# The results of two more chunks read back and mixed on VectorE in a gated attention and mixture-of-experts layer

## The chip, the cores and the metric

The kernel runs on one core of a Trainium2 chip. The metric is device microseconds (us) from the start to the end of one execution. Engines are named as in the profile: PE is TensorE (PEld its weight loads), DVE is VectorE, ACT is ScalarE, POOL is GpSimd, SP is SyncE, which here only issues DMAs.

## The reference, cut to what matters

The input is 128 x 64 tokens of width 128. Each token attends over its own 16 heads of 8 values (with a causal mask over heads), and the result goes through a mixture of eight experts, of which a router picks two per token, and one shared expert.

```python
x = x + tanh(g_xattn) * attention(layernorm(x), ctx, ctx)
h = layernorm(x)
shared = (silu(h @ sw1) * (h @ sw3)) @ sw2
logits = h @ router_w.T + experts_bias
rw, sel = top_k(logits, 2); rw = softmax(rw)
moe = sum over the 2 chosen e of rw_e * (silu(h @ w1[e]) * (h @ w3[e])) @ w2[e]
x = x + tanh(g_ffn) * (moe + shared)
```

All is float32; layernorms have no learned scale.

## The kernel before, in words

**Chunks.** The 64 tiles of 128 tokens are cut into nine chunks, numbered here from 0 to 8 as in the code: chunks 0 and 8 have four tiles, the others eight. The "fifth and sixth" of the change are chunks 4 and 5.

**Attention of a chunk.** DVE forms the products of queries and keys by 16 diagonals (`qk`, lines 841 and 846), takes the softmax with ACT's exponential into the buffer `ex` (lines 850 to 862), and multiplies with the values (`pv`, line 873) into six buffers `pv`. PE adds the 16 products up in PSUM with an identity matrix (`SUM`, lines 1278 and 1280). DVE scales the sum (`att`, line 902) and adds the residual (`x1`, line 907).

**Second layernorm and routing.** Its moments come from ACT or DVE, POOL computes the power (`inv2`, line 721), ACT normalises (`ln2b`, line 1129), PE transposes (`turn`, line 1288) and forms logits, DVE picks the two experts and the slots (`top`, `pos`, `tab`), PE counts ranks (`rank`).

**Dispatch.** POOL writes each token's row with an indirect DMA into its expert's place in HBM, `rows_in` (`scatter`, line 746, 16 issues for a chunk of eight tiles). A *block* is 128 such rows of one expert; there are 142, taken in 72 pairs numbered 0 to 71. SP loads a block into one of 16 buffers `xr` (line 618) once the block sixteen earlier has been written out. PE transposes it (`tr`, line 1318), multiplies it with the first weights (`upR`, line 1352), ACT and DVE apply the gate (`sil` line 1216, `eo` line 1053), PE multiplies with the second weights (`down`, line 1385), ACT scales (`yr`, line 1237), and POOL writes the rows to `ybuf` in HBM in the order of the tokens (`post`, line 754, one indirect DMA a block). The shared expert works on 32 pairs of tiles (`upS` line 1334, `down`). Its result leaves PSUM as `xo`: on ACT (`scaled`, line 1228) for pairs of chunks 0 to 5, on DVE together with the residual (`shared`, line 1070) for chunks 6 to 8. The list `PLAIN` names these last chunks.

**Bringing both together.** For chunks 0 to 5, POOL adds the residual `x1` to `xo` by an accumulating DMA (`residual`, line 762), and later adds the two expert results from `ybuf` by two more (`accumulate`, line 771). For chunks in `PLAIN`, SP reads both results back from `ybuf` with plain DMAs into the `pv` buffers (`back`, line 634), and DVE adds them to `xo` (`mix`, lines 1077 and 1082, two halves of two instructions). SP writes the result out (`result`, line 641). Results of chunks 0 to 5 are complete with the posts of pair 47; those of 6 and 7 with pair 67; those of 8 with pair 71.

**What sets the order.** Every engine runs a fixed list. `planned()` builds all five with a greedy planner: of the tasks that could start within `AHEAD` of the soonest on their engine it takes the one with the lowest number in `URG`. Durations in it are constants; the lists follow from those and these two tables. The number of instructions that an engine has to run does not depend on them.

## Time and profile before

| What | Value |
|---|---|
| Median of three runs | 568.05 us (566.85 to 568.71) |
| The profiled execution's own time | 571.73 us |
| Its span in the trace | 570.0 us |
| PE busy | 461.5 us (81%) |
| DVE busy | 463.7 us (81%) |
| ACT busy | 343.5 us (60%) |
| POOL busy | 350.1 us (61%) |
| DMA, mean | 150 GB/s |

The span is one execution, from its first to its last instruction. A busy time counts only what the engine computes (on POOL also the making of DMA descriptors). The profiled execution took 3.7 us more than the median of the three runs.

### The profile page before, as it was taken

The numbers are of one execution on the slowest core, as the hardware profiler recorded it, in microseconds if no ns is written. First come the engines' busy times: TensorE is split into PE (matmuls) and PEld (weight loads), VectorE is DVE, ScalarE is ACT, GpSimd is POOL, SyncE is SP. The second block draws the span as 40 slices with busy tenths as digits, with TensorE's granted clock in tenths as the row PEclk, the third lists the DMA queues.
The fourth block names the chain that finished last, engine by engine and source line by source line (L and its number), as shares of the span: only waits on it lengthen the run. The fifth ranks groups of instructions, "written<-read, shape, count | busy, mean of one in ns | idle before, by whom it ended". The sixth has DMA issues, their size and how long they took to land.

```text
span 570.0 us, 11670 instructions
## 1 busy us (share of the span) xinstructions
PE 461.5 (81%) x3016; PEld 386.1 (68%) x3016; DVE 463.7 (81%) x1001; ACT 343.5 (60%) x1103; POOL 350.1 (61%) x367
## 2 busy tenths in 40 slices
PE   0255864981999999999999999999799999978760
PEld 0244442651768976987798689968699988877750
DVE  8999899999799999999999999999586337543224
ACT  4418639727885994899499759932582544433220
POOL 2100622387157778776777677887747778787471
PEclk9996885996799999999999999999799999998895
DMA  6601130016645692677168645752655565669587
GB/s 226 172 5 69 38 116 5 6 42 184 191 116 140 184 260 67 191 203 217 50 207 210 183 131 184 214 155 65 184 167 160 159 202 120 162 152 216 170 221 256
DMA packets 61024, 85.51 MB, mean 150 GB/s; under 512 B 10094, under 2 KB 35962, under 8 KB 60960
## 3 DMA queue, kind: packets, MB, share of 16 engines
q1 hardware_dynamic: 49440, 59.18, 35.6%
q0 software_dynamic: 11232, 25.58, 17.3%
q8 instruction: 27, 0.44, 0.3%
q14 instruction: 37, 0.30, 0.2%
q10 hardware_dynamic: 288, 0.00, 0.0%
HBM read 59.14 MB, written 25.71 MB: 149 GB/s over the span
## 4 chain that ended last, share of the span: by engine, by line
PE 46%; DVE 17%; POOL 12%; issue 9%; ACT 7%; DMA 5%; SPq 2%; DVEq 0%; POOLq 0%; ACTq 0%
PE ps_g L1352 14%; PE ps_y L1385 10%; PE ps_o L1280 8%; PE ps_g L1334 6%; POOL rows_in L746 6%; DVE work L841 4%; DVE work L846 4%; PE ps_o L1278 4%; POOL ybuf L754 3%; ACT xn L1129 3%; DVE pv L873 3%; POOL rstd L721 2%; PE ps_r L1318 2%; DMA ybuf<-yr,xr 2%; DMA xr<-rows_in 1%
## 5 line engine op out<-in xcount | busy, mean ns | idle before, releaser
L754 POOL DMA_INDIRECT ybuf<-yr,xr x142 | 145.0, 1021 | 72.5 <-issue 47.7
L746 POOL DMA_INDIRECT rows_in<-xn,idx x128 | 143.0, 1117 | 39.1 <-issue 38.8
L1352 PE MATMUL ps_g<-xrT,wq 128*128 128x128 f32 x1136 | 144.0, 282 | 6.6 <-ACT xrT L1223 6.3
L1352 PEld LDWEIGHTS ps_g<-xrT,wq 128*128 128x128 f32 x1136 | 136.6, 197 | 8.6 <-ACT xrT L1223 7.6
L1385 PE MATMUL ps_y<-w2s,eo 128*128 (+1 forms) x824 | 114.4, 283 | 15.9 <-issue 5.9
L1385 PEld LDWEIGHTS ps_y<-w2s,eo 128*128 128x128 f32 x824 | 105.0, 196 | 30.1 <-issue 24.9
L1053 DVE TENSOR_TENSOR eo<-sil,ps_g 128x512 f32<-128x512 f32 (+1 forms) x104 | 70.0, 674 | 50.4 <-PE ps_g L1352 36.3
L1280 PE MATMUL ps_o<-pv,ident 128*128 128x512 f32 (+9 forms) x288 | 102.2, 476 | 2.8 <-DVE pv L873 2.8
L873 DVE TENSOR_TENSOR pv<-ex,ct 128x512 f32<-128x512 f32 (+21 forms) x144 | 90.4, 651 | 7.1 <-PE ps_o L1280 5.6
L841 DVE TENSOR_TENSOR work<-xn,ct 128x512 f32<-128x512 f32 (+21 forms) x144 | 93.6, 651 | 1.4 <-issue 1.1
L846 DVE TENSOR_REDUCE work<-work 128x64 f32<-128x512 f32 (+21 forms) x144 | 92.6, 648 | 0.0
L1223 ACT COPY xrT<-ps_r 128x256 f32<-128x256 f32 (+1 forms) x72 | 26.4, 366 | 90.2 <-PE ps_r L1318 89.2
L1216 ACT ACTIVATE sil<-ps_g 128x512 f32<-128x512 f32 (+1 forms) x104 | 61.2, 591 | 27.2 <-PE ps_g L1352 14.7
L1280 PEld LDWEIGHTS ps_o<-pv,ident 128*128 128x128 f32 x288 | 51.2, 195 | 26.4 <-issue 13.8
L1334 PE MATMUL ps_g<-xnT,ws 128*128 128x256 f32 x256 | 65.7, 404 | 0.0
L721 POOL TENSOR_TENSOR rstd<-ve,mhalf 128x8 f32<-128x8 f32 (+1 forms) x18 | 30.3, 1686 | 56.6 <-ACT ve L1156 53.4
L1278 PE MATMUL ps_o<-pv,ident 128*128 128x256 f32 (+11 forms) x144 | 46.2, 404 | 18.6 <-DVE pv L873 16.9
L1129 ACT ACTIVATE xn<-x,shift,rstd 128x128 f32<-128x128 f32 x128 | 53.0, 486 | 8.2 <-POOL shift L724 8.0
L1237 ACT ACTIVATE yr<-ps_y,xr 128x128 f32<-128x128 f32 x142 | 44.5, 366 | 20.1 <-PE ps_y L1385 18.0
L1334 PEld LDWEIGHTS ps_g<-xnT,ws 128*128 128x128 f32 x256 | 49.7, 204 | 7.5 <-issue 1.4
L1278 PEld LDWEIGHTS ps_o<-pv,ident 128*128 128x128 f32 x144 | 27.2, 200 | 38.3 <-issue 32.9
L1288 PE MATMUL ps_o<-ident,xn 128*128 128x128 f32 x64 | 12.6, 332 | 29.2 <-ACT xn L1129 29.1
(129 smaller groups left out, 498.5 us busy)
## 6 DMA issues: line engine op xcount, KB each, us to landing
wq<-wall SPq DMA_DIRECT2D x104, 256.0 KB
xr<-rows_in SPq DMA_DIRECT2D x142, 65.0 KB, 2.6
xo<-ybuf POOLq DMA_DIRECT2D x10, 512.0 KB, 7.1
xt<-in_x SPq DMA_DIRECT2D x7, 512.0 KB, 5.0
ct<-in_ctx SPq DMA_DIRECT2D x7, 512.0 KB, 6.2
out<-xo SPq DMA_DIRECT2D x7, 512.0 KB
xo<-x POOLq DMA_DIRECT2D x5, 512.0 KB
ybuf<-yr,xr POOLq DMA_INDIRECT x142
```

Of the source, the lines that this page charges most:

```text
L746: pool.indirect_dma_start(rows_in, bass.IndirectOffsetOnAxis(ap=idx[:, c % 2, k, t:t + 1], axis=0), xn2[:, c % XN, k, t], None).then_inc(s ...
L754: pool.indirect_dma_start(ybuf, bass.IndirectOffsetOnAxis(ap=xr_i[:, BLOCK[c, r + a] % XG, D + 1:DW], axis=0), yr[:, i % YR, a], None, bou ...
L841: nc.vector.tensor_tensor(tiled(diag(prod, PR, m, g), n), xn1[:, 0:n, g * HD:], ch[:, :, 0:WIDTH[g]], ALU.mult).then_inc(s["qk"], 1)
L846: nc.vector.tensor_reduce(sc[:, 0:n, g - 1:NH, g - 1], paired(diag(prod, PR, m, g - 1), n), X, ALU.add).then_inc(s["score"], 1)
L873: nc.vector.tensor_tensor(paired(diag(pv, PV, m, g), n), ex[:, 0:n, g:NH, g].unsqueeze(3).broadcast_to([P, n, NH - g, HD]), by_head(ch)[:, ...
L1053: nc.vector.tensor_tensor(eo[:, n % 2, :, 0:w], sil[:, n % 2, :, 0:w], ps_g[n % 2][:, 1, :, 0:w], ALU.mult).then_inc(s["eo"], 1)
L1129: nc.scalar.activation(dst[:, t], src[:, c % 2, t], ACT.Identity, bias=shift[w][:, c % 2, t:t + 1], scale=rstd[w][:, c % 2, t:t + 1]).then ...
L1278: last = nc.tensor.matmul(OUT[:, 0, 0:TILE[m], g * HD:], ident[:], products[:, :, 0:split], start=(g == 0), stop=(g == SUMMED_LOW[m]))
L1280: last = nc.tensor.matmul(OUT[:, 1, 0:TILE[m], max(g * HD - HALF_D, 0):], ident[:], products[:, :, split:], start=(g == 0), stop=(g == SUM ...
L1334: last = nc.tensor.matmul(ps_g[n % 2][:, half, q % HC], ws[:, q * P:(q + 1) * P], xnT[:, c % XT, t:t + 2], start=True, stop=True)
L1352: last = nc.tensor.matmul(ps_g[n % 2][:, half, q % HC, a * P:(a + 1) * P], wq[:, b % WR, q * P:(q + 1) * P], xrT[:, i % 3, a * P:(a + 1) * P],
L1385: last = nc.tensor.matmul(ps_y[:, a * D:(a + 1) * D], eo[:, n % 2, c, a * P:(a + 1) * P], w[:, c * D:(c + 1) * D], start=(c == 0), stop=(c ...
```

## The change

`PLAIN` now begins at chunk 4. So for chunks 4 and 5 POOL's residual and its two accumulating DMAs go away, the shared expert's results leave PSUM on DVE with the residual (eight pairs more), SP reads the expert results back, and DVE mixes them. The rows of chunk 4 are read into the part of the `pv` buffers that chunk 6 uses later, those of chunk 5 into `ex`. Three waits come with that: chunk 5's read waits for the last softmax sum, chunk 6's for chunk 4's mixes, and every read, as before, for the last `SUM` of chunk 8. The tables `URG` and `AHEAD` get new numbers.

```diff
-    PLAIN = range(CHUNKS - 3, CHUNKS)
+    PLAIN = range(CHUNKS - 5, CHUNKS)
     SCALED = OFF[PLAIN[0]] // 2
-    LATE = {c: 2 * sum(TILE[a] for a in PLAIN if a < c) for c in PLAIN}
+    LATE = {c: 2 * sum(TILE[a] for a in range(CHUNKS - 3, c)) for c in PLAIN if c >= CHUNKS - 3}
+    LATE[CHUNKS - 5] = LATE[CHUNKS - 3]
...
-        URG = {('sp', 'load'): -69.4, ('dve', 'ln1a'): -175.7, ('pool', 'inv1'): -83.9,
...
+        URG = {('sp', 'load'): -73.7, ('dve', 'ln1a'): -131.4, ('pool', 'inv1'): -92.7, ('dve', 'scores'): 162,
...
+        flat_ex = ex[:].rearrange("p t h j -> p (t h j)")
...
         def late(c, k):
             n = TILE[c]
+            if c == CHUNKS - 4:
+                return flat_ex[:, k * n * D:(k + 1) * n * D].rearrange("p (t d) -> p t d", t=n)
...
             def back(c):
                 sp.wait_ge(s["o"], sums_to(CHUNKS - 1, NH))
+                if c == CHUNKS - 4:
+                    sp.wait_ge(s["sum"], 2 * CHUNKS)
+                if c == CHUNKS - 3:
+                    sp.wait_ge(s["mix"], 4)
```

Up to about the middle of chunk 5 the lists of all engines are the same. From there on they differ; the lines of the changed kernel are seven higher from the issue code on.

**PE, at the transposes (`turn`, L1288, now L1295) of chunk 7**, with the shared expert's first product (L1334, now L1341) beside them. Before:

```order
L1385 MATMUL ps_y<-w2s,eo 128x128
L1334 MATMUL ps_g<-xnT,ws 128x256 x4
L1288 MATMUL ps_o<-ident,xn 128x128 x4
L1385 ISA
L1385 MATMUL ps_y<-w2s,eo 128x128
```

Now:

```order
L1392 ISA
L1392 MATMUL ps_y<-w2s,eo 128x128
L1295 MATMUL ps_o<-ident,xn 128x128 x8
L1341 MATMUL ps_g<-xnT,ws 128x256 x8
L1392 ISA
```

The transposes came after the first products of pairs 37 to 40 and one shared pair, counted from the end of chunk 7's `SUM`; now they come, all eight at once, after those of pairs 39 to 44 and one shared pair. Ahead of each chunk's `SUM` stand more routed pairs: before chunk 6's up to pair 29 (27 before), before chunk 7's up to 38 (36 before). By the end of chunk 8's `SUM`, PE has run one routed and one shared pair more than before.

**POOL, its end**, after the posts (L754, now L761) that follow chunk 8's scatter. L771 (now L778) are the accumulating DMAs. Before:

```order
L754 DMA ybuf<-yr,xr 16512x128 x9
L771 DMA xo<-ybuf 128x1024 x2
L754 DMA ybuf<-yr,xr 16512x128 x6
L771 DMA xo<-ybuf 128x1024 x2
L754 DMA ybuf<-yr,xr 16512x128 x6
L771 DMA xo<-ybuf 128x1024 x2
L754 DMA ybuf<-yr,xr 16512x128 x10
L771 DMA xo<-ybuf 128x1024 x2
L754 DMA ybuf<-yr,xr 16512x128 x8
L771 DMA xo<-ybuf 128x1024
```

Now:

```order
L761 DMA ybuf<-yr,xr 16512x128 x7
L778 DMA xo<-ybuf 128x1024 x2
L761 DMA ybuf<-yr,xr 16512x128 x8
L778 DMA xo<-ybuf 128x1024 x2
L761 DMA ybuf<-yr,xr 16512x128 x8
L778 DMA xo<-ybuf 128x1024
L761 DMA ybuf<-yr,xr 16512x128 x16
```

Of nine accumulates five are left, none after pair 63. Ahead of chunk 8's scatter POOL now posts one pair less than before (up to pair 50 and, behind the first accumulate, 51, with seven pairs since `inv2` of chunk 8 instead of eight).

**DVE, among the copies of weights (L1064, now L1071) and gates (L1053, now L1060) of chunk 7's pairs.** Before:

```order
L1064 COPY wq<-work 128x512
L1053 TENSOR_TENSOR eo<-sil,ps_g 128x512
L1062 TENSOR_LOAD table
L1062 ISA x2
L1064 ISA
L1064 COPY wq<-work 128x512
```

Now:

```order
L1071 COPY wq<-work 128x512
L1084 TENSOR_TENSOR pv<-pv 128x512
L1089 TENSOR_TENSOR xo<-xo,pv 128x512
L1060 TENSOR_TENSOR eo<-sil,ps_g 128x512
L1084 TENSOR_TENSOR pv<-pv 128x512
L1089 TENSOR_TENSOR xo<-xo,pv 128x512
```

The mixes of chunk 4 stand around the gate of pair 56, those of chunk 5 behind that of pair 57. On SP, chunk 4's read is put behind the load of block 116 and chunk 5's behind that of block 118, just ahead of the eight writes of zeros that close the experts' queues (`zero`, line 626); the results of chunks 2 to 5 are written after the last block, where before those of 2 and 3 stood among the blocks and those of 4 and 5 among the reads of the end.

## Rows read from the trace of the kernel before

**Rows 1.** Stretch, length, busy PE, PEld, DVE, ACT, POOL, PE's clock, DMA share, GB/s

```profile
266.00:319.00 53.00, 51.16 (x348) 42.74 (x347) 51.44 (x101) 42.45 (x143) 38.79 (x39) 1.00 0.58 169
319.00:372.00 53.00, 52.88 (x373) 45.47 (x372) 52.22 (x106) 42.61 (x144) 40.73 (x41) 1.00 0.59 168
372.00:425.00 53.00, 49.83 (x313) 40.95 (x313) 44.51 (x115) 25.99 (x61) 37.46 (x34) 0.94 0.50 138
478.00:531.00 53.00, 43.20 (x348) 40.59 (x346) 25.67 (x50) 19.68 (x51) 40.79 (x41) 0.97 0.78 178
```

**Rows 2.** Waits between 400 and 416 us: who, for whom, total, times, longest

```profile
ACT xn L1129 <- POOL shift L724: 4.2, 1, 4.2
PE ps_o L1288 <- ACT xn L1129: 3.2, 1, 3.2
```

**Rows 3.** PE in order of time: start, us, then idle before and releaser

```profile
401.34 1.89 PE L1334 MATMUL ps_g<-xnT,ws 128*128 128x256 f32 x8
406.39 1.08 PE L1288 MATMUL ps_o<-ident,xn 128*128 128x128 f32 x4 [3.15 <-ACT xn L1129]
407.26 1.91 PE L1385 MATMUL ps_y<-w2s,eo 128*128 x8
409.40 3.39 PE L1334 MATMUL ps_g<-xnT,ws 128*128 128x256 f32 x8
```

**Rows 4.** The chain that ended last, steps of one pair at full clock

```profile
441.54 1.79 PE ps_g L1352 x16
443.33 0.89 PE ps_y L1385 x8
444.22 0.22 PE ps_r L1318 x2
```

**Rows 5.** POOL in order of time, from chunk 8's scatter on

```profile
475.03 1.02 POOL L771 DMA_DIRECT2D xo<-ybuf  x1
...
490.15 1.00 POOL L754 DMA_INDIRECT ybuf<-yr,xr  x1 [0.30 <-issue]
...
513.69 1.08 POOL L754 DMA_INDIRECT ybuf<-yr,xr  x1 [0.30 <-issue]
...
521.42 1.93 POOL L771 DMA_DIRECT2D xo<-ybuf  x2
...
533.25 0.98 POOL L754 DMA_INDIRECT ybuf<-yr,xr  x1 [3.70 <-ACT yr L1237]
555.58 1.39 POOL L754 DMA_INDIRECT ybuf<-yr,xr  x1 [0.30 <-issue]
```

**Rows 6.** PE's wait for a block, in order of time

```profile
531.21 0.33 PE L1318 MATMUL ps_r<-ident,xr 128*128 128x128 f32 x1 [2.32 <-DMA xr<-rows_in]
```

**Rows 7.** The chain that ended last: landings in the tail

```profile
505.09 6.55 DMA ybuf<-yr,xr
...
523.08 8.08 DMA xr<-rows_in
...
559.39 4.97 DMA pv<-ybuf
```

**Rows 8.** DMA issues: engine, KB each, median us to landing

```profile
xt<-in_x SPq DMA_DIRECT2D x2, 256.0 KB, 3.9
```

**Rows 9.** Line of the shared results on DVE; waits for it, 370 to 570 us

```profile
L1070 DVE SCALAR_TENSOR_TENSOR xo<-ps_y,tg,x 128x256 f32<-128x256 f32 x10 | 4.8, 477 | 3.6 <-PE ps_y L1385 3.3
...
PE ps_y L1385 <- DVE xo L1070: 0.6, 1, 0.6
```

**Rows 10.** DVE in order of time: a whole mix of 128x512

```profile
554.62 0.69 DVE L1077 TENSOR_TENSOR pv<-pv 128x512 f32<-128x512 f32 x1 [5.12 <-DMA pv<-ybuf]
```

**Rows 11.** Landings of the reads back (all six)

```profile
DMA to landing us min/median/max: 4.4/8.6/10.9
```

**Rows 12.** POOL's scatter issues (L746) beside a full and a half-idle DVE

```profile
372.00:392.00 20.00, 16.25 (x13) 1.00 0.40 111
432.00:452.00 20.00, 14.88 (x16) 1.00 0.60 170
```

More of the change, by code:

```diff
@@ L129, in planned @@
     def planned():
-        URG = {('sp', 'load'): -69.4, ('dve', 'ln1a'): -175.7, ('pool', 'inv1'): -83.9,
-               ('dve', 'scores'): 234.7, ('act', 'ln1b'): -133.5, ('act', 'exp'): -27.1,
-               ('dve', 'values'): 20.1, ('pe', 'sums'): -78.7, ('dve', 'sum'): 82.3, ('dve', 'chain'): -6.6,
-               ('act', 'chain'): 41.4, ('pool', 'inv2'): -24.9, ('pe', 'chain'): -98.1, ('act', 'again'): 41.4,
-               ('dve', 'tab'): -90.8, ('pool', 'scatter'): -79.9, ('pool', 'residual'): -48.4,
-               ('pool', 'gather'): -125.1, ('sp', 'result'): -78.4, ('act', 'nsum'): 95.5,
-               ('dve', 'slow'): -28.4, ('sp', 'zero'): -29.7, ('sp', 'back'): -10.7, ('dve', 'mix'): -5.5,
-               ('sp', 'block'): -144.6, ('dve', 'copy'): -16.3, ('pe', 'turn'): -54.9, ('act', 'xrT'): -87.3,
-               ('pe', 'upR'): 39.3, ('pool', 'post'): -16.9, ('pe', 'upS'): 56.1, ('act', 'sil'): -38.4,
-               ('dve', 'eo'): -70.4, ('pe', 'down'): -112.1, ('act', 'yr'): -76.5, ('act', 'scaled'): -244,
-               ('dve', 'xo'): -76.2}
@@ L141, in planned @@
-        AHEAD = {'back': 1.5, 'block': 0.8, 'chain': 0.2, 'copy': 0.2, 'down': 0, 'eo': 0, 'exp': 0.4,
-                 'gather': 0.8, 'inv1': 0.8, 'inv2': 0.8, 'ln1a': 0.2, 'ln1b': 0.4, 'post': 0.4,
-                 'residual': 0.8, 'result': 1.5, 'scatter': 3, 'scores': 0.2, 'sil': 0.2, 'slow': 1.5,
-                 'sum': 0.4, 'sums': 3, 'tab': 0, 'turn': 0.2, 'upR': 0, 'upS': 0, 'values': 0.2, 'xrT': 0.8}
+        URG = {('sp', 'load'): -73.7, ('dve', 'ln1a'): -131.4, ('pool', 'inv1'): -92.7, ('dve', 'scores'): 162,
+               ('act', 'ln1b'): -75.8, ('act', 'exp'): -22.7, ('dve', 'values'): -59.1, ('pe', 'sums'): -102.6,
+               ('dve', 'sum'): 123.2, ('dve', 'chain'): -59.6, ('act', 'chain'): -3.8, ('pool', 'inv2'): -45.2,
+               ('pe', 'chain'): -151.6, ('act', 'again'): 52.1, ('dve', 'tab'): -135.4,
+               ('pool', 'scatter'): -91.2, ('pool', 'residual'): 0.5, ('pool', 'gather'): -99.4,
+               ('sp', 'result'): -88.6, ('act', 'nsum'): 143, ('dve', 'slow'): -71.4, ('sp', 'back'): 33.9,
+               ('dve', 'mix'): -100.6, ('sp', 'zero'): 87.2, ('sp', 'block'): -113.6, ('dve', 'copy'): 24.3,
+               ('pe', 'turn'): -92.5, ('act', 'xrT'): -88.2, ('pe', 'upR'): 32.4, ('pool', 'post'): 16.5,
+               ('pe', 'upS'): 141.2, ('act', 'sil'): -52, ('dve', 'eo'): -103.1, ('pe', 'down'): -175.2,
+               ('act', 'yr'): -69.3, ('act', 'scaled'): -146, ('dve', 'xo'): -23.9}
@@ L145, in planned @@
+        AHEAD = {'back': 1.5, 'block': 1.5, 'chain': 0.4, 'copy': 0.2, 'down': 0, 'eo': 0, 'exp': 0.4,
+                 'gather': 0, 'inv1': 0.8, 'inv2': 1.5, 'ln1a': 0.2, 'ln1b': 0.2, 'post': 0.2, 'residual': 0.8,
+                 'result': 0, 'scatter': 3, 'scores': 1.5, 'sil': 0.2, 'slow': 0.2, 'sum': 1.5, 'sums': 1.5,
+                 'tab': 0, 'turn': 0, 'upR': 0, 'upS': 0.8, 'values': 0.2, 'xrT': 1.5}
         HOP = .15
@@ L273, in planned @@
             if c in PLAIN:
-                put("sp", "back", ("back", c), 1.0, [(("post", covered(c)), 3.)] + waits(("SUM", CHUNKS - 1, SUMMED[-1][-1])))
+                put("sp", "back", ("back", c), 1.0, [(("post", covered(c)), 3.)] + waits(("SUM", CHUNKS - 1, SUMMED[-1][-1]), ("sum", CHUNKS - 1, 1), ("mix", c - 2, 1) if c == CHUNKS - 3 else None))
                 for h in range(2):
```

## The prediction

> **What bounds the kernel now.** I read the stretches first: what is busy where. Between 266 and 372 us both PE and VectorE are full: 51.2 and 51.4 of 53 us, then 52.9 and 52.2 [rows 1]. Up to 425 VectorE falls to 44.5 and PE to 49.8, with a granted clock of 0.94, and from 478 to 531 PE is down to 43.2 while the DMA share rises to 0.78. So there is time to be had in two places, and the rest of the program is a full PE.
>
> The first place is the transposes of chunk 7. The waits between 400 and 416 us show a chain: ScalarE waited 4.2 us for GpSimd's shift, PE 3.2 us for ScalarE's normalised tiles [rows 2]. In order of time PE stands still for 3.15 us, and behind that the same instructions run at half the clock: the shared first product takes 3.39 us where it took 1.89 just before, the second products 1.91 us [rows 3] where eight of them take 0.89 in the chain at full clock [rows 4]. With 3.15 idle, 1.50 and 1.02 lost to the clock, the place costs 5.7 us. GpSimd was late because its list had a scatter and three posts in front of that power, and PE had nothing put in between.
>
> The second place is the tail. GpSimd there works without a pause but for 0.30 us between two indirect DMAs: the accumulate at 475.03, chunk 8's scatter, the first post after it at 490.15, the couple of accumulates at 521.42 [rows 5]. A post is 0.98 + 0.30 = 1.28 us, a pair 2.56; PE needs 1.79 + 0.89 + 0.22 = 2.90 for a pair [rows 4]. But from pair 60 (513.69) to the last block of pair 71 (555.58) there are 23 blocks in 41.9 us, 3.64 a pair [rows 5]. Neither engine is that slow. It is the ring of sixteen blocks: a block is loaded only when the one sixteen earlier (eight pairs) has landed in memory, and with accumulating DMAs beside it that landing took 6.55 us and the load 8.08 [rows 7]. PE then waits 2.32 us for a block [rows 6] and GpSimd 3.70 us for its result [rows 5]. After the last post come its landing, a read back of 4.97 us [rows 7], the mix and the output.
>
> **The change, part by part.** The sum is made against the profiled execution (571.73 us); the median of the runs is 3.7 us below it, and I take the difference over to that.
>
> *Transposes of chunk 7.* They now come behind six routed pairs and one shared pair instead of four and one, so about 2 x 2.90 = 5.8 us more work stands ahead of them, and the power of chunk 7 stands ahead of three posts (6 x 1.28 = 7.7 us) that it was behind. Each alone covers the 3.15 us. I take the whole 5.7 us off PE. But this isn't the end's gain. The extra pairs ahead of `SUM` push chunk 7's and 8's attention back. By the end of chunk 8's sum PE has run one routed pair (2.90) and one shared pair (1.89 + 0.89 = 2.78) more, 5.7 us: as much as the stall gave. So the sum of chunk 8 should not end earlier, and the surplus counts after it. What reaches the tail is what GpSimd sees, and it has one pair less to post ahead of chunk 8's scatter: **-2.6 us** (bounds: 0, if PE's ranks come later, and -5.7).
>
> *Accumulates.* The residuals of chunks 4 and 5 (two issues) leave a stretch where GpSimd had room: nothing. In the tail two accumulates cost 1.93 us and a pause of 0.30, 2.2 together [rows 5]. Ahead of the last post there were four such couples (8.9 us); there are now two and a single one (1.27), 5.7: **-3.2 us**. The last one, of chunk 5, went out after the last post and is counted under the end.
>
> *Landings.* The couple at 521.42 shared the DMA engines with the load that took 8.08 us [rows 7], and two outputs were issued by SP at that time; one accumulate and both outputs are gone from there. The pause of 3.70 us [rows 5] that followed should shrink. The bounds are 0 and -3.7; I take most of it, **-2.6 us**, as the two couples before it stay where they were. Against it stands that the new list transposes pairs 64 to 66 two steps ahead of their products, where it was one, so that a late block stops PE earlier.
>
> *Shared results on VectorE.* Eight evictions go from ScalarE to VectorE, 477 ns each [rows 9], 3.8 us more on the full engine between 290 and 400. PE's next second product waits for each. But PE has 5.8 us more routed work ahead of chunk 6's sum, which covers most of that; **+0.5 us** (bounds 0, and 8 x 1.13 = 9.0, if each of the eight stands behind a 0.65 us product and costs its own 0.48 too).
>
> *Reads back and mixes.* Both reads bring 1 MB each on SP's queue, from about the time of the accumulate at 475.03 on. They landed in 4.4 to 10.9 us, median 8.6 [rows 11]. From their places in the lists I reckon some 7.5 us between the issue of chunk 4's read and the gate of pair 55, behind which the first mix stands, and some 10 for chunk 5's. So VectorE may stop for 1 to 3.4 us at the first and hardly at the second. The eight instructions at 0.69 us [rows 10] are 5.5 us on an engine that has 27 of 53 us free there [rows 1]. PE is then ahead of GpSimd's posts, and that covers most: **+0.5 us** (bounds 0 and +3.4). If the cover is gone, pair 56's gate is late by the wait and two mixes.
>
> *Mixes beside GpSimd.* Beside a full VectorE 13 scatter issues took 16.25 us, 1.25 each; beside a half idle one 16 took 14.88, 0.93 each [rows 12]. With five issues beside the mixes that is 5 x 0.32: **+1.0 us** after rounding down for the part that overlaps a pause (bounds 0 and 5.5, the whole of the mixes). The Trainium skill, in "SBUF — State Buffer", section "Who interferes with whom", says that a tensor_tensor with both inputs in SBUF contends with reads of GpSimd and that the loser waits for the whole instruction; a mix is of that kind, and by this rule the sum would get up to 5.5 us instead of 1.0. Rows 12 agree in direction, with a quarter of the size.
>
> *The end.* Chunk 5's accumulate and output no longer run beside the last read back. That took 4.97 us [rows 7] for two times 256 KB; loads of 256 KB took 3.9 [rows 8]: **-1.0 us** (bounds 0 and -2).
>
> Sum: -2.6 - 3.2 - 2.6 + 0.5 + 0.5 + 1.0 - 1.0 = -7.4 us. That gives 564.3 for the profiled execution and **560.6 us** for the median.
>
> **The rivals.** *The ring keeps its pace.* If the 3.64 us a pair are set by the landings that stay (two couples of accumulates, and now 2 MB of reads and the zeros just ahead), GpSimd's saved time turns into pauses: only the end's 1.0 us and perhaps 1.0 of the scatter's are left: 568.05 - 2.0 = 566.0. For it: neither engine was the slowest in the tail. Against: the longest landings fell on the couple that is now halved. Chance 0.14.
>
> *Mixes hold GpSimd.* The lock of the mixes costs 5.5 us instead of 1.0: 560.6 + 4.5 = 565.1. For it are single scatter issues beside a full VectorE, against it the mean in rows 12. Chance 0.06.
>
> *Slower: VectorE becomes the engine that is waited for.* Between 290 and 400 us it has under 1.6 us free in 53 [rows 1], and it gets the eight evictions. If each costs PE 1.13 us (9.0), and the first mix the full 3.4, the result is 560.6 - 1.0 + 9.0 + 3.4 = 572.0. It decides from the point where VectorE loses over 7 us by the end of chunk 8's sum, so that the scatter starts later than it did by as much as the tail saves. For it: a full engine, evictions in strict order. Against: PE waited only once for such an eviction from 370 us on, where all ten of them lie, for 0.6 us [rows 9]. Chance 0.15.
>
> *The change doesn't do what it says.* The issues are counted in the lists: five accumulates are left of nine in the tail. I give nothing to this.
>
> **How the numbers follow.** The forecast has 0.65, the ring 0.14, the lock 0.06, the slower case 0.15. The best case takes -5.7, -3.2, -3.7 and -2, and no cost: 553.4. The range is 553.0 to 569.5; it holds the forecast and the two mild rivals, leaves out most of the slower case and a little of a still better one. A measurement of this kernel tells about 0.3% (1.7 us) from no change, so faster means under 566.3 and slower over 569.8. Faster: nearly all of the forecast (0.63), half of the ring (0.07) and most of the lock (0.05) = 0.75. Same: 0.10, from the rest of these and 0.02 of the slower case. Slower: 0.13 of that case and 0.02 of the forecast's own tail = 0.15.
>
> **What would show it.** Right: no wait of PE for the transposes of chunk 7, full clock there; the accumulate at 475.03, just ahead of chunk 8's scatter, begins 2 to 3 us earlier; a single accumulate near 520 and no pause of GpSimd over 2 us after it; the last post ends 7 to 8 us earlier than at 557.0. Wrong: the sum of chunk 8 ends over 5 us later; VectorE idle over 3 us ahead of the first mix with the gate of pair 56 behind it; 3.6 us a pair from pair 60 on as before. The second place is the one I trust least: if the tail's pace stays, my two terms of 3.2 and 2.6 fall together.

## The result and the profile after

The changed kernel takes **564.99 us** (median of 9 runs, 560.94 to 568.49), the kernel before beside it 568.33 us (9 runs, 566.85 to 573.01). The ratio is 0.9937, with a 95% interval of 0.9908 to 0.9966. So it is faster, by 0.6% where 1.3% was forecast (560.6 us), and inside the range. The profiled execution is its slowest of the nine: 568.49 us with a span of 566.7, to compare with 571.73 and 570.0. The same kernel was therefore profiled a second time among the experiments, at 564.2 us with a span of 562.4.

The stretches of the changed kernel, with the columns of [rows 1]:

```profile
319.00:372.00 53.00, 51.16 (x345) 42.47 (x344) 49.47 (x83) 36.39 (x108) 42.67 (x38) 1.00 0.62 179
372.00:425.00 53.00, 51.83 (x352) 42.87 (x351) 48.11 (x129) 33.86 (x88) 40.52 (x39) 1.00 0.49 138
478.00:531.00 53.00, 44.26 (x334) 42.20 (x333) 28.13 (x59) 17.82 (x46) 34.42 (x34) 0.90 0.68 168
```

From 372 to 425 us PE is 2.0 us fuller than in [rows 1] and its clock is 1.00, where it was 0.94. From 478 to 531 the reverse holds: GpSimd is busy for 34.4 us where it was for 40.8, the clock is lower (0.90 for 0.97), and PE has gained only a microsecond. One place is cured, the other isn't.

PE in order of time at the transposes of chunk 7, and the wait that is left of [rows 2]:

```profile
411.19 1.06 PE L1392 MATMUL ps_y<-w2s,eo 128*128 x8
412.08 1.04 PE L1295 MATMUL ps_o<-ident,xn 128*128 128x128 f32 x8
```

```profile
ACT xn L1136 <- POOL shift L731: 0.4, 1, 0.4
```

No brackets: PE comes to the transposes without standing still, and ScalarE's wait for the shift has gone from 4.2 us to 0.4. The stall of [rows 3] is gone.

GpSimd in order of time, from chunk 8's scatter on (L753 are scatters, L761 posts):

```profile
473.90 0.99 POOL L753 DMA_INDIRECT rows_in<-xn,idx  x1 [0.50 <-issue]
...
486.60 1.00 POOL L761 DMA_INDIRECT ybuf<-yr,xr  x1 [0.30 <-ACT yr L1244]
487.90 1.41 POOL L761 DMA_INDIRECT ybuf<-yr,xr  x1 [0.30 <-issue]
...
521.46 0.98 POOL L761 DMA_INDIRECT ybuf<-yr,xr  x1 [7.33 <-ACT yr L1244]
...
527.00 0.98 POOL L761 DMA_INDIRECT ybuf<-yr,xr  x1 [3.28 <-ACT yr L1244]
```

The first post of pair 52 is out at 486.60 instead of 490.15 [rows 5], so GpSimd enters the tail 3.5 us ahead of the profile before. From 514 us on it pauses for 7.33 and again for 3.28 us, waiting for results that ScalarE hasn't evicted. All pauses over 0.9 us from there to the last post come to 14.8 us; before, they came to 9.2.

VectorE in order of time at the mixes (L1084 and L1089), the gates (L1060) and the copies of weights (L1071):

```profile
487.77 0.67 DVE L1084 TENSOR_TENSOR pv<-pv 128x512 f32<-128x512 f32 x1
...
494.48 0.69 DVE L1089 TENSOR_TENSOR xo<-xo,ex 128x512 f32<-128x512 f32 x1
495.09 0.68 DVE L1060 TENSOR_TENSOR eo<-sil,ps_g 128x512 f32<-128x512 f32 x1
495.69 0.42 DVE L1071 COPY wq<-work 128x512 f32 x1
...
500.35 0.43 DVE L1071 COPY wq<-work 128x512 f32 x1 [1.69 <-issue]
501.16 0.43 DVE L1071 COPY wq<-work 128x512 f32 x1 [0.39 <-issue]
502.54 0.43 DVE L1071 COPY wq<-work 128x512 f32 x1 [0.95 <-PE ps_g L1359]
502.88 0.68 DVE L1060 TENSOR_TENSOR eo<-sil,ps_g 128x512 f32<-128x512 f32 x1
```

No mix waits for its read back. Between 487.77 and 495.09 VectorE has eight mix instructions between its gates (the gate at 495.09 is pair 58's), and then come seven copies in a row (of blocks 116 to 122) before the gate of pair 59, at 502.88. Before the change that gate was at 497.72, and the copies 117 to 123 stood two, three and two behind the gates of pairs 56, 57 and 58.

PE in order of time beside it:

```profile
493.57 1.15 PE L1392 MATMUL ps_y<-w2s,eo 128*128 x8
495.76 1.15 PE L1392 MATMUL ps_y<-w2s,eo 128*128 x8 [1.03 <-DVE eo L1060]
497.86 1.90 PE L1392 MATMUL ps_y<-w2s,eo 128*128 x8 [0.94 <-ACT yr L1244]
499.55 2.88 PE L1359 MATMUL ps_g<-xrT,wq 128*128 128x128 f32 x16
503.74 1.15 PE L1392 MATMUL ps_y<-w2s,eo 128*128 x8 [1.32 <-DVE eo L1060]
504.73 0.38 PE L1325 MATMUL ps_r<-ident,xr 128*128 128x128 f32 x2
...
519.27 0.47 PE L1325 MATMUL ps_r<-ident,xr 128*128 128x128 f32 x1 [3.85 <-DMA xr<-rows_in]
519.54 3.62 PE L1359 MATMUL ps_g<-xrT,wq 128*128 128x128 f32 x16
```

Three second products (pairs 56 to 58, the first three lines) stand in a row with nothing from L1359 among them, and the first product of pair 59 stands behind them. Before the change it stood ahead of the second product of pair 58 and started at 495.67. All second products use one PSUM buffer, so each of the three has to wait until ScalarE has evicted the one before: they start 2.1 to 2.2 us apart. The mixes don't hold them. The gate of pair 58 ends at 495.77, and its product starts at 497.86, when ScalarE is through with pair 57; the wait of 1.03 us is put down to a gate by the profile, but pair 57's own gate had ended at 492.38. The first product of pair 59, 1.79 us at full clock [rows 4], then takes 2.88, and the transposes of pair 60 start at 504.73; in the profile before they started at 500.4. PE itself had no lead of 3.5 us to lose: the first product of pair 56 started at 485.34 for 485.77 before. **On PE 0.4 us ahead have become 4.3 us behind.**

The pause of 7.33 us is another matter. The second product of pair 61 had ended at 515.31, but ScalarE's list has the copy of pair 65's transposed rows ahead of its eviction, and that waits for PE, which waits 3.85 us for pair 65's block. ScalarE in order of time, and the landings of this execution's last chain:

```profile
519.78 0.37 ACT L1230 COPY xrT<-ps_r 128x256 f32<-128x256 f32 x1 [6.28 <-PE ps_r L1325]
520.05 0.63 ACT L1244 ACTIVATE yr<-ps_y,xr 128x128 f32<-128x128 f32 x2
```

```profile
500.07 8.03 DMA ybuf<-yr,xr
...
512.42 6.81 DMA xr<-rows_in
```

So in this execution the last chain runs through the ring: the landing of a post of pair 56, 8.03 us (6.55 on the chain before [rows 7]), the loads that SP issues behind it up to pair 65's second block, and PE's wait.

The chain that ended last, the landing of the last post and the last read back:

```profile
556.49 2.21 DMA ybuf<-yr,xr
...
559.15 3.27 DMA pv<-ybuf
```

They took 3.37 and 4.97 us before, the second in [rows 7], the first here:

```profile
555.58 3.37 DMA ybuf<-yr,xr
```

From the end of the last post to the end of the span it is 9.1 us now, 13.0 before.

The same marks for both profiles of the changed kernel, in us:

| profile | first scatter of chunk 8 | post 52 | transposes 60 | end of last post | post 52 to last post | after it |
|---|---|---|---|---|---|---|
| before | 477.3 | 490.2 | 500.4 | 557.0 | 66.8 | 13.0 |
| changed | 473.9 | 486.6 | 504.7 | 557.6 | 71.0 | 9.1 |
| changed, second profile | 473.7 | 486.3 | 505.2 | 553.1 | 66.8 | 9.3 |

Two kernels of the experiments have the lists of before up to post 52 (`e10_no_accumulates` and `e8_accumulates_earlier`). Their first scatter starts at 476.1 and 475.0 and their post 52 at 488.7 and 487.5, so the profile before was late there. Against the mean of these three profiles the changed kernel has its scatter 2.2 us and its post 52 2.2 us earlier, not 3.4 and 3.5.

So the change gained in front of the tail and behind it. In the tail itself (from post 52 to the last post), where it took away three issues and where I had put 5.8 of 7.4 us, it gained nothing.

### The profile page after: what moved, and what is told of

The parts are those of the page before. It is cut to its first block, busy times and chain, and to the rows that moved or that the text cites. A ratio compares the mean times of both kernels' runs of the same rounds, so it can differ in the third digit from the quotient of the medians.

```text
span 566.7 us, 11678 instructions
## 1 busy us (share of the span) xinstructions
PE 461.7 (81%) x3016; PEld 386.3 (68%) x3016; DVE 471.1 (83%) x1017; ACT 341.0 (60%) x1095; POOL 347.3 (61%) x361
## 4 chain that ended last, share of the span: by engine, by line
PE 36%; DVE 20%; POOL 17%; issue 11%; ACT 10%; DMA 4%; SPq 1%; POOLq 0%; ACTq 0%; DVEq 0%
PE ps_g L1359 11%; POOL rows_in L753 10%; PE ps_y L1392 8%; PE ps_o L1287 6%; DVE work L848 5%; PE ps_g L1341 4%; DVE work L853 4%; ACT xn L1136 4%; POOL ybuf L761 3%; PE ps_o L1285 3%; DVE pv L880 3%; POOL rstd L728 2%; DVE eo L1060 2%; DMA ybuf<-yr,xr 2%; PE ps_r L1325 2%
## 5 line engine op out<-in xcount | busy, mean ns | idle before, releaser
L761 POOL DMA_INDIRECT ybuf<-yr,xr x142 | 150.6, 1061 | 74.9 <-issue 41.2
L753 POOL DMA_INDIRECT rows_in<-xn,idx x128 | 140.9, 1101 | 38.0 <-issue 37.3
L1359 PE MATMUL ps_g<-xrT,wq 128*128 128x128 f32 x1136 | 145.7, 284 | 5.5 <-ACT xrT L1230 5.4
L1359 PEld LDWEIGHTS ps_g<-xrT,wq 128*128 128x128 f32 x1136 | 139.1, 200 | 7.0 <-ACT xrT L1230 6.3
L1060 DVE TENSOR_TENSOR eo<-sil,ps_g 128x512 f32<-128x512 f32 (+1 forms) x104 | 70.1, 675 | 39.7 <-PE ps_g L1359 32.5
L1341 PE MATMUL ps_g<-xnT,ws 128*128 128x256 f32 x256 | 64.5, 398 | 0.5 <-ACT sil L1223 0.5
L1341 PEld LDWEIGHTS ps_g<-xnT,ws 128*128 128x128 f32 x256 | 48.5, 200 | 8.5 <-issue 1.6
L1136 ACT ACTIVATE xn<-xt,shift,rstd 128x128 f32<-128x128 f32 x60 | 24.0, 480 | 22.2 <-POOL shift L731 19.4
```

The source lines that it names most:

```text
L753: pool.indirect_dma_start(rows_in, bass.IndirectOffsetOnAxis(ap=idx[:, c % 2, k, t:t + 1], axis=0), xn2[:, c % XN, k, t], None).then_inc(s ...
L761: pool.indirect_dma_start(ybuf, bass.IndirectOffsetOnAxis(ap=xr_i[:, BLOCK[c, r + a] % XG, D + 1:DW], axis=0), yr[:, i % YR, a], None, bou ...
L1060: nc.vector.tensor_tensor(eo[:, n % 2, :, 0:w], sil[:, n % 2, :, 0:w], ps_g[n % 2][:, 1, :, 0:w], ALU.mult).then_inc(s["eo"], 1)
L1136: nc.scalar.activation(dst[:, t], src[:, c % 2, t], ACT.Identity, bias=shift[w][:, c % 2, t:t + 1], scale=rstd[w][:, c % 2, t:t + 1]).then ...
L1341: last = nc.tensor.matmul(ps_g[n % 2][:, half, q % HC], ws[:, q * P:(q + 1) * P], xnT[:, c % XT, t:t + 2], start=True, stop=True)
L1359: last = nc.tensor.matmul(ps_g[n % 2][:, half, q % HC, a * P:(a + 1) * P], wq[:, b % WR, q * P:(q + 1) * P], xrT[:, i % 3, a * P:(a + 1) * P],
```

## Experiments

Each was timed in rounds beside the kernel before, on the same chip; the chip differs from batch to batch, so compare ratios. The two last columns are from one profile each, and profiles of one code differ there by up to 4.2 us. Units of an engine's list were moved with a helper that stands behind `ORDER, SEQ = planned()`, and only the calls are shown below:

```
    at = {pair: n for n, pair in enumerate(SEQ)}
    def moved(engine, unit, behind):
        ORDER[engine].remove(unit)
        ORDER[engine].insert(ORDER[engine].index(behind) + 1, unit)
```

| kernel | median us | range | runs | ratio to before (95%) | post 52 to last post | after it |
|---|---|---|---|---|---|---|
| a2_changed_again | 565.73 | 560.68 to 569.36 | 12 | 0.9947 (0.9906 to 0.9988) | 66.8 | 9.3 |
| e3_tables_alone | 572.26 | 568.55 to 574.59 | 12 | 1.0075 (1.0045 to 1.0105) | 65.4 | 16.5 |
| e5_change_by_hand | 563.24 | 561.87 to 566.93 | 12 | 0.9934 (0.9901 to 0.9967) | 66.3 | 9.3 |
| e10_no_accumulates | 562.01 | 560.0 to 564.41 | 8 | 0.9886 (0.9846 to 0.9925) | 61.9 | 9.9 |
| e8_accumulates_earlier | 569.36 | 566.54 to 573.01 | 12 | 1.0026 (0.999 to 1.0062) | 66.6 | 12.0 |
| e11_power_ahead | 570.44 | 566.28 to 573.12 | 12 | 1.0031 (0.9996 to 1.0066) | 66.6 | 12.7 |
| e1_one_ahead | 565.65 | 561.29 to 569.48 | 12 | 0.9979 (0.9942 to 1.0016) | 67.3 | 9.2 |
| e4_table_first | 569.87 | 566.26 to 572.42 | 12 | 1.0041 (1.0009 to 1.0073) | 70.4 | 9.2 |
| e6_mixes_later | 561.91 | 559.97 to 563.44 | 6 | 0.9872 (0.9823 to 0.9922) | 65.3 | 9.3 |
| e12 (e6 again) | 562.72 | 557.66 to 565.95 | 12 | 0.9901 (0.9868 to 0.9933) | 66.3 | 9.1 |
| e7_changed_mixes_later | 565.8 | 563.31 to 569.07 | 12 | 0.9962 (0.9928 to 0.9995) | 67.5 | 9.2 |
| e13_order_alone | 566.61 | 565.11 to 570.28 | 12 | 0.9985 (0.9963 to 1.0007) | 69.8 | 9.3 |
| e14_copies_and_mixes | 562.43 | 560.98 to 566.74 | 6 | 0.9912 (0.9879 to 0.9945) | 68.8 | 9.2 |
| e9_tail_as_before | 560.6 | 559.06 to 563.59 | 6 | 0.9884 (0.9839 to 0.9928) | 63.6 | 8.9 |
| e15 (e9 again) | 561.44 | 557.14 to 562.1 | 6 | 0.9876 (0.9841 to 0.9912) | 65.6 | 9.3 |

### New tables or moved work?

The changed kernel itself again, for its spread:

> The changed kernel once more, beside the three that follow, since single executions of it lie 4 us to either side of its median. Ratio to the kernel before 0.991 to 0.997, as measured; its profile shows how much the tail's pauses of GpSimd vary between executions of one kernel.

565.73 us: its executions lie anywhere between 560.7 and 569.4. In its profile the wait of 3.85 us for a block is missing, which is most of the 4.3 us between the two profiles. That wait is an accident of some executions, and no explanation may rest on it alone. Here the last chain has no landing of the ring in it; it runs through VectorE's copies and the gate of pair 59. The first product of pair 59 had ended at 500.19, three copies still stood ahead of the gate, and PE's second product waited for it:

```profile
503.48 1.94 PE L1392 MATMUL ps_y<-w2s,eo 128*128 x8 [3.28 <-DVE eo L1060]
```

The kernel before with nothing but the new `URG` and `AHEAD`:

```
-        URG = {('sp', 'load'): -69.4, ('dve', 'ln1a'): -175.7, ...
+        URG = {('sp', 'load'): -73.7, ('dve', 'ln1a'): -131.4, ...
```

> The kernel before with the new tables URG and AHEAD alone, chunks 4 and 5 still brought together by accumulating DMAs. The planner then gives other lists than in either kernel, so this tells what the tables are worth without the change that they were made for. If the gain is mostly the new order (stall at chunk 7's transposes gone, scatter of chunk 8 earlier): 565 to 567. If the order alone gives nothing because the tail takes it back: 568 to 570. Slower than 570 if the tables fit only the changed work.

It is slower, 1.0075. The lists of before with the change's moves alone, placed as in the changed kernel (and its code for the buffers and the waits of the reads back):

```
+    for c in (4, 5):
+        for unit in ("res", c), ("acc", c, 0), ("acc", c, 1):
+            ORDER["pool"].remove(unit)
+        ...
+    moved("sp", ("back", 4), ("block", 116))
+    moved("sp", ("back", 5), ("block", 118))
+    moved("dve", ("mix", 4, 0), ("copy", 114))
+    moved("dve", ("mix", 4, 1), ("eo", at["R", 56]))
+    moved("dve", ("mix", 5, 1), ("eo", at["R", 57]))
+    moved("dve", ("mix", 5, 0), ("eo", at["R", 57]))
```

> The kernel before with the change of the two chunks alone: all lists as the old tables give them, but the residuals and accumulates of chunks 4 and 5 taken out of GpSimd's list, their eight shared results moved to VectorE behind the next gate, the two reads back and the mixes put at the places that they have in the changed kernel. The stall at chunk 7's transposes stays. My forecast's terms for the tail (accumulates -3.2, landings -2.6, end -1.0, against 0.5, 0.5 and 1.0) would give -4.8, about 563.5. If the ring keeps its pace and only the end is shortened (by the 3.9 us that the two profiles show from the last post's end to the end of the span): about 564.5, with GpSimd's pauses grown by what it saved. If the evictions on the full VectorE cost: over 568.

0.9934 against the change's 0.9937 and 0.9947: the moved work alone gives the whole gain, and the new orders, with their cured stall and earlier scatter, add nothing to it that these intervals (0.3% to either side, 1.8 us) could show. Here the mixes do hold PE. Between the gates of pairs 57 and 58 stand four mix instructions and three copies, the first product of pair 58 ends at 493.63, and its gate starts at 499.04. PE's second product of pair 58:

```profile
499.90 2.07 PE L1420 MATMUL ps_y<-w2s,eo 128*128 x8 [3.02 <-DVE eo L1088]
```

### What the accumulates are worth

They are left out, and nothing takes their place (the routed part of chunks 4 and 5 is missing from the output):

```
+    for c in (4, 5):
+        for k in range(K):
+            ORDER["pool"].remove(("acc", c, k))
```

> The kernel before without the four accumulates of chunks 4 and 5; nothing takes their place (this leaves out the routed experts' part of these two chunks' output, and only prices the issues and transfers). My forecast's terms: 3.2 (issues) + 2.6 (landings) + 1.0 (end) = 6.8 us less plus the one issue in the end, so 560.5 to 562 us, ratio 0.987 to 0.989. Rival, the ring keeps its pace: the issues turn into pauses, only the end's gain of 3.9 us seen in the changed kernel is left: 564 to 565 us, ratio 0.993. A gain over 9 us would say that the accumulates slow the landings of the ring more than one load and one pause show.

562.01 us, 0.9886: at the upper end of what my terms gave. From post 52 to the last it takes 61.9 us instead of 66.8, which is 4.9 of the predicted 5.8, and what follows is 3.1 us shorter. GpSimd at the single accumulate near 520 us, and the next post:

```profile
519.97 1.00 POOL L780 DMA_DIRECT2D xo<-ybuf  x1
522.33 1.05 POOL L763 DMA_INDIRECT ybuf<-yr,xr  x1 [1.36 <-ACT yr L1246]
```

No pause in its tail is longer than 1.36 us; before there was one of 3.70 [rows 5]. The chain at its end:

```profile
549.51 2.20 DMA ybuf<-yr,xr
...
552.15 3.36 DMA pv<-ybuf
```

So the saving is real: with these four issues gone the tail's pace changes. The kernel made by hand differs from this one by the residuals, the shared results, the reads back and the mixes. Its ratio is 0.9934 for 0.9886, 2.7 us more (the intervals overlap in part), and its tail takes 66.3 us for 61.9, 4.4 more. That is the price of what replaces the accumulates.

Only moved, the last accumulates of chunks 4 and 5 to behind posts 65 and 68, ahead of the end:

```
+    moved("pool", ("acc", 4, 1), ("post", 65))
+    moved("pool", ("acc", 5, 0), ("acc", 4, 1))
+    moved("pool", ("acc", 5, 1), ("post", 68))
+    moved("sp", ("result", 4), ("result", 3))
+    moved("sp", ("result", 5), ("result", 4))
```

> The kernel before, with no new mix and no new read: only the last three accumulating DMAs (chunk 4's second, both of chunk 5) put two to three pairs of posts earlier in GpSimd's list, so that none is left behind the last post, and the outputs of chunks 4 and 5 issued ahead of the last reads back. If the end's 3.9 us (from the end of the last post to the end of the span: 13.0 before, 9.1 changed) come from clearing the DMA engines of that last accumulate and output: the end shrinks to 9 to 10 and the kernel is 1.5 to 3.5 us faster than before, ratio 0.994 to 0.997. If they come from taking accumulates off altogether: ratio 0.998 to 1.002.

The same as before (1.0026), and the end takes 12.0 us, 1.0 less than before. It is the work that has to go, not its place.

### What the stall is worth

```
+    moved("pool", ("inv2", 7), ("scatter", 6, 7))
```

> The kernel before with one unit moved: GpSimd takes the second power of chunk 7 behind the eight scatter issues of chunk 6 and ahead of posts 33 to 35 instead of behind them. PE's wait for the transposes of chunk 7 (3.15 us) should shrink to under 1 and the clock stay up. My forecast counted the stall at nothing for the end by itself (in the change, the six routed pairs ahead took its room) but as 5.7 us of PE: alone it should then give up to 5.7 us at chunk 8's sum and 562 to 565 us, ratio 0.990 to 0.995. Rival, the time is given back (posts late by the wait of GpSimd for the mean, VectorE full up to chunk 8's sum): same, 0.998 to 1.002.

1.0031, no gain. PE in order of time shows why (L1295 are the transposes of chunk 7):

```profile
402.55 0.60 PE L1295 MATMUL ps_o<-ident,xn 128*128 128x128 f32 x4
404.67 1.15 PE L1392 MATMUL ps_y<-w2s,eo 128*128 x8 [1.52 <-ACT yr L1244]
...
408.24 0.40 PE L1325 MATMUL ps_r<-ident,xr 128*128 128x128 f32 x1 [2.06 <-DMA xr<-rows_in]
```

The transposes have lost their wait, and PE stops twice right behind them, for 1.52 us for a result's eviction and for 2.06 us for a block. My reading, which no further run tests, is that the posts that now stand behind the power go out later, and what waits for them comes late. The last sum of chunk 8 ends at 438.6 us against 439.3, and the first scatter of chunk 8 starts at 476.4 against 477.3.

### Where the tail gives it back

Transposes 63 to 66 one step ahead of their products instead of two:

```
+    moved("pe", ("tr", 63), ("upR", 61))
+    ...
+    moved("act", ("xrT", 63), ("sil", at["R", 61]))
+    ...
```

> The changed kernel with one edit of its lists: in the tail PE transposes pairs 63 to 66 one step ahead of their products, as the kernel before did, instead of two (and ScalarE copies them so). Theory A (a late block in the ring of sixteen stops PE and ScalarE earlier when it is transposed two steps ahead, so that finished results wait behind it and GpSimd runs dry): GpSimd's pause of 7.33 us near 514 shrinks to under 4, the post of pair 61 comes 3 to 5 us earlier, and the kernel is 1.5 to 4 us faster than the changed one, 561 to 563.5. Theory B (the mixes on VectorE hold up the gates of pairs 56 to 59, and the loads are late whatever the lists do): within 1 us of the changed kernel, 564 to 566.

565.65 us, no gain. Chunk 8's table steps on VectorE in one run:

```
+    for i in range(2, PLACED[-1]):
+        moved("dve", ("tab", CHUNKS - 1, i), ("tab", CHUNKS - 1, i - 1))
```

> The changed kernel with one edit: VectorE does the small steps of chunk 8's table in one run, ahead of the copies of weights that stood between them, so that SP gets the eight closing writes of zeros earlier (they began at 483.3 us although chunk 8's scatter began 3.4 us earlier than before). Theory A (the tail starts when SP is through with the zeros): the zeros begin at 477 to 479, the load of block 119 comes 2 to 4 us earlier (294 to 292 behind 200, i.e. near 491), and the kernel is 1 to 4 us faster than the changed one. Theory B (the load of block 119 waits for the landing of the post sixteen blocks earlier, which comes at about 490 to 491, and the copies delayed by the run cost as much): within 1 us of the changed kernel.

Slower than the changed kernel, 569.87 us: the scatter comes later (476.1 for 473.9), as GpSimd waits 2.44 us for VectorE's slots, and so does the first product of pair 53, which needs two of the copies (478.1 for 474.8). Both of these ideas fell.

The by-hand kernel with its four mix halves one by one behind the gates of pairs 60 to 63:

```
-    moved("dve", ("mix", 4, 0), ("copy", 114))
+    moved("dve", ("mix", 4, 0), ("eo", at["R", 60]))
+    ...
+    moved("dve", ("mix", 5, 1), ("eo", at["R", 63]))
```

> The change by hand on the old lists (e5), with the four halves of the mixes of chunks 4 and 5 each behind the gate of one pair, from pair 60 to 63, instead of in a bunch around pairs 55 to 57. In e5 and in the changed kernel the transposes of pair 60 start at 504.7 us, against 500.4 before, though GpSimd is ahead there. Theory B (5.5 us of mixes plus the copies queued behind them delay the gates of pairs 58 and 59, and that holds PE): the transposes of pair 60 come at 499 to 501, and the kernel is 1.5 to 4 us faster than e5: ratio 0.986 to 0.990. Theory A (the ring of sixteen and its landings set the pace): pair 60 is earlier, but the last post is not, and the ratio stays at 0.992 to 0.995.

> The kernel with the change's moves done by hand on the lists of before and the mixes behind gates 60 to 63, a second time, beside the others of this call: if its 561.9 us and ratio of 0.987 were no accident, it repeats within 0.3%: 560.5 to 563.5 us, ratio 0.984 to 0.991, with no execution over 565.

561.91 and 562.72 us, with transposes 60 at 498.5 and 496.2 where the kernel by hand had 504.8. The medians are 1.3 and 0.5 us below its 563.24, the ratios 0.9872 and 0.9901 for 0.9934; the intervals overlap, so the gain is likely and not shown. The same four lines on the changed kernel's lists:

> The same edit of the mixes on the changed kernel with its new lists. Theory B: 1.5 to 4 us faster than the changed kernel, ratio 0.987 to 0.991. Theory A: the same as the changed kernel within 1 us.

Nothing (565.8 us, transposes 60 at 506.2). The three second products start at 493.54, 495.54 and 497.64 us, where they did with the mixes ahead of them, and the seven copies still stand ahead of the gate of pair 59:

```profile
504.70 1.70 PE L1403 MATMUL ps_y<-w2s,eo 128*128 x8 [4.12 <-DVE eo L1071]
```

So on these lists it isn't the mixes that hold PE but the row of second products and the row of copies. Next both, on the changed kernel: the mixes behind gates 60 to 63, the transposes one step ahead, and

```
+    moved("pe", ("upR", 59), ("down", at["R", 57]))
+    for n, some in (58, (122, 123)), (57, (119, 120, 121)), (56, (117, 118)), (55, (115, 116)):
+        for b in reversed(some):
+            moved("dve", ("copy", b), ("copy", 114) if n == 55 else ("eo", at["R", n]))
```

> The changed kernel's own lists, with the tail put in the order of the kernel before from pair 56 on: the four mix halves behind the gates of pairs 60 to 63, copies 115 to 123 each ahead of the gates as before, transposes 63 to 66 one step ahead instead of two, first product 59 ahead of the second product of pair 58. Theory B (the lead of 3.5 us at post 52 is lost in the tail's order, by the mixes and by the copies and products around gates 56 to 59): transpose 60 near 499 to 501 us instead of 504.7, no clump of executions over 566, 560 to 562 us, ratio to the kernel before 0.985 to 0.990. Rival (what the new lists cost lies ahead of the tail, in chunk 8's table and the shared pairs): transpose 60 stays at 504 or later and the ratio at 0.994 to 0.997.

> The same kernel as e9_tail_as_before a second time, beside the two others: 559.5 to 562.5 us, ratio 0.985 to 0.990, if its six runs told the truth.

560.6 and 561.44 us, 0.9884 and 0.9876: the best on these lists. (That it is the time of the forecast is chance, it is another kernel.) GpSimd in order of time, its longest pause in this tail:

```profile
514.16 0.98 POOL L784 DMA_INDIRECT ybuf<-yr,xr  x1 [2.88 <-ACT yr L1267]
```

Then the same order with the mixes left where the change put them:

> The changed kernel with copies 115 to 123 each ahead of the gates as before, transposes 63 to 66 one step ahead and first product 59 ahead of second product 58, but the mixes where the change put them, between copy 114 and the gate of pair 58. If the order alone was the loss, it gives what e9_tail_as_before gave: 560 to 562 us, ratio 0.988. If mixes and order each use up VectorE's room there (my theory), it stays at what e5_change_by_hand gave with the same pieces on the lists of before: 562.5 to 565 us, ratio 0.991 to 0.995, with transpose 60 at 502 to 505.

This went past both expectations: 566.61 us, 0.9985, no better than the changed kernel and probably worse (the intervals just overlap). VectorE in order of time, between the gates of pairs 57 and 58:

```profile
494.00 0.67 DVE L1083 TENSOR_TENSOR eo<-sil,ps_g 128x512 f32<-128x512 f32 x1
494.60 0.68 DVE L1107 TENSOR_TENSOR ex<-ex 128x512 f32<-128x512 f32 x1
...
496.85 0.69 DVE L1112 TENSOR_TENSOR xo<-xo,ex 128x512 f32<-128x512 f32 x1
497.74 0.50 DVE L1094 COPY wq<-work 128x512 f32 x1 [0.20 <-issue]
499.06 0.43 DVE L1094 COPY wq<-work 128x512 f32 x1 [0.82 <-PE ps_g L1382]
500.70 0.56 DVE L1094 COPY wq<-work 128x512 f32 x1 [1.21 <-issue]
501.18 0.67 DVE L1083 TENSOR_TENSOR eo<-sil,ps_g 128x512 f32<-128x512 f32 x1
```

With four mix instructions and three copies between them the two gates are 7.2 us apart, where a pair costs PE 2.90 [rows 4], and the second product of pair 58 follows at 502.03, after a wait of 3.30 us for its gate. This is what the kernel made by hand has too. On the lists of before the same pieces in about the same places gave 563.24 us; why this one is 3 us worse isn't settled. At last, the mixes and copies of e9 with the transposes two steps ahead again:

> e9_tail_as_before without its transposes one step ahead: pairs 63 to 66 are again transposed two steps ahead of their products. If copies and mixes were the whole loss: 560 to 562 us, ratio 0.988, as with one step. If late blocks cost by themselves: 563 to 565 us, ratio 0.992, and in some executions a wait of PE over 3 us for the block of pair 65 or 66.

562.43 us, 1.0 to 1.8 above e9's two medians. Two of its six executions took 565.81 and 566.74, and the profile, of the second, has a pause of GpSimd of 5.5 us. The intervals overlap, so the price of the second step ahead isn't settled either.

The four kernels make a table of two by two, on the changed kernel's lists:

| | copies and products as changed | as in the kernel before |
|---|---|---|
| mixes where the change put them | 564.99, 565.73 | 566.61 |
| mixes behind gates 60 to 63 | 565.8 | 560.6, 561.44 |

(The right column has the transposes one step ahead as well; without them it is 562.43, see above.) Neither edit alone gains, both together give 3 to 4 us. The profiles show why: two things hold PE there, the mixes ahead of the gates and the row of second products and copies, and taking one away leaves the other. A part of the gain isn't from the tail, though: in both profiles of e9's code the last sum of chunk 8 ends 1.8 to 2.1 us earlier than in the first of the changed kernel (440.0 and 439.6 against 441.8), though the lists are the same up to there. Why is open. From post 52 to the last post its gain is 1.2 and 3.2 us against the second profile of the changed kernel (65.6 and 63.6 against 66.8).

## Why the forecast was half right

**The stall, and the scatter (predicted -2.6).** As forecast, the wait and the low clock are gone from 400 to 416 us, and GpSimd starts the scatter 3.4 us earlier than in the profile before (473.90 for 477.3), 1.1 to 2.2 earlier than in the two kernels with the same lists up to there. The term held where it was put. It was also right that the stall's 5.7 us of PE would not reach the end, but not for the forecast's reason alone: I let the extra pairs take them, and in e11, without any extra pair, they gave nothing either. And the 2.6 us did not reach the end: the kernel made by hand, without the new lists, is as fast.

**Accumulates (-3.2) and landings (-2.6).** As the price of the accumulates both terms held: 4.9 of 5.8 us when nothing took their place. In the changed kernel they came to nothing. The step that failed is the one that priced what replaces them, **"reads back and mixes +0.5"**, and with it the sentence that PE is ahead of the posts and that this covers most. I bounded it by a wait for the reads, 0 and 3.4 us, and called the eight mixes free since VectorE had 27 of 53 us to spare. The reads were on time, and there was no such wait. But the free time lies in gaps between instructions that PE waits for, and PE can use a gate every 2.90 us. On the lists of before, 5.5 us of mixes and the copies around them held the gate of pair 58 for 5.4 us and PE for 3.0. By difference the replacements cost 4.4 us of the tail there (66.3 for 61.9) and 2.7 us of the whole, where I had given 1.5 (0.5, and 1.0 for GpSimd beside the mixes), or 2.0 with the shared results. On the new lists the mixes themselves are not what held PE (e7), but the row of three second products with pair 59's first product behind it, and the row of seven copies. The forecast weighed the early transposes of the new tail, and put these two rows at nothing. In the shorter of the two profiles the new lists and the replacements together cost 4.9 us of the tail (66.8 for 61.9), in the longer one, whose chain went through the ring, 9.1.

**Shared results on VectorE (+0.5).** Of the changed kernel's waits between 266 and 440 us, the longest of PE is for such an eviction:

```profile
PE ps_y L1392 <- DVE xo L1077: 0.7, 1, 0.7
```

It is 0.7 us in all, and VectorE is less full from 319 to 372 us than it was, 49.5 us for 52.2 in [rows 1]. The term held, and the kernel made by hand, with the same evictions, ends chunk 8's last sum 1.0 us earlier than before (438.3 for 439.3). In the changed kernel it ends 2.5 us later (441.8). The forecast set one routed and one shared pair more ahead of it, 5.7 us, against the stall's 5.7; at most 3.2 of the stall's came back there.

**Mixes beside GpSimd (+1.0).** This held. The posts over 13 us of tail, before and after the change:

```profile
490.00:503.00 13.00, 8.92 (x9) 1.00 0.47 131
```

```profile
486.50:499.50 13.00, 8.89 (x8) 0.95 0.61 153
```

8.92 / 9 = 0.99 us each, and 8.89 / 8 = 1.11 beside the mixes: 8 x 0.12 = 1.0 us. The window cuts the last of the eight short; with it whole (1.07 us) the sum is 1.2. The Trainium skill ("SBUF — State Buffer", "Who interferes with whom") says that a VectorE instruction with two SBUF inputs contends with a GpSimd instruction that reads SBUF. The trace agrees that a post can be held (1.41 us at 487.90), but the sum is about a fifth of the mixes' 5.5 us.

**The end (-1.0).** Right in direction and mis-sized: 3.9 us, from 13.0 to 9.1. I had counted only the faster read back (1.7 measured). The last post's landing also shortened, by 1.2, and I had not counted that; the last 1.0 I can't put down to a single row. With the accumulates away but the outputs left it was 9.9, with the accumulates only earlier 12.0, so most of it comes from taking them away. That this gave 2.9 us more than its term hid a part of what the tail lost, and was luck. The Trainium skill ("DMA: Bandwidth & Descriptors", "Queues, rings and completion order") says that each DMA engine takes turns between the queues that have work for it, a packet at a time; the two landings of the last chain, 1.2 and 1.7 us shorter beside one transfer less, agree with it.

**The sum.** Ahead of post 52, from it to the last post, and behind that, the first profile of the changed kernel differs from before by -3.6 + 4.2 - 3.9 = -3.3 us, the second by -3.9 + 0 - 3.7 = -7.6; these are the differences of the spans (566.7 and 562.4 for 570.0). The medians differ by 3.3 us, less than the mean of the two, and the profiled execution of before was itself 3.4 us above its median; a part of that lay ahead of post 52, as the two kernels with the same lists show. The rival "the ring keeps its pace" came nearer to the measured time (566.0). In the first profile its chain came about as well, with a landing of 8.03 us and a load of 6.81. In the second it did not: there the chain runs through VectorE's copies ahead of the gate of pair 59. What the slower rival feared, VectorE as the engine that is waited for, came about in the tail and not between 290 and 400 us.

Still open: why the order put back without moving the mixes loses time on these lists and not on those of before, what a block transposed two steps ahead costs by itself, and how often an execution's chain goes through the ring.

## What to carry to other kernels

A busy share doesn't say whether work fits: before you move 5.5 us onto a half idle engine, look in order of time at the gap between two of its instructions that others wait for, and spread the work one piece to a gap (that alone was worth 0.5 to 1.3 us here, not clear of the noise). When work moves to another engine, price the removal and the replacement in kernels of their own; here the removal was worth 6 to 7 us and the replacement took nearly half of it. When moving a piece of work away changes nothing, look for the next thing that holds the same instruction, and take both away at once. And a stall that is removed is worth nothing until it is shown what stands behind it.

## What the runs showed of the chip

Without the accumulating DMAs of chunks 4 and 5, 512 KB each, more is shorter than their own issues (an accumulate's takes 1.00 us, at 519.97 above): the landing of the last post fell from 3.37 us to 2.21 in the changed kernel and 2.20 in e10, and the last read back, of two times 256 KB, from 4.97 to 3.27 and 3.36.

Identical code differs between executions from the start. In the two profiles of the changed kernel the last sum of chunk 1 ends at 78.0 and 76.9 us, and of 21 executions the fastest took 560.68 and the slowest 569.36 us.
